# 53 edges of each chunk scattered row by row by SyncE, 24 full tiles by GpSimd

**Trace summary.** One profiled execution on the slowest core, in us unless ns is written; L12 is line 12 of the kernel. 1 busy time (PEld: TensorE's weight loads), 2 busy tenths in 40 slices (PEclk: granted clock), 3 DMA queues, 4 the chain that ended last, 5 costly groups with the idle time before them and its releaser, 6 DMA issues.

```text
span 4182.5 us, 86513 instructions
## 1 busy us (share of the span) xinstructions
PE 2945.1 (70%) x19988; PEld 2213.7 (53%) x19988; DVE 2474.7 (59%) x10126; ACT 1835.6 (44%) x5913; POOL 3047.7 (73%) x3143
## 2 busy tenths in 40 slices
PE   5677668876666666666666678777886777768757
PEld 3455446654444444444444456666665555546645
DVE  5466438863333333333343368888885777748867
ACT  4444444454444444444444444444444444443435
POOL 5777777777777777777777777777777777777740
PEclk8577558865555555555555578888886888858878
DMA  7899974411111111111111143433322333224434
GB/s 297 334 381 376 344 276 119 119 26 26 25 26 26 26 26 26 26 26 26 25 26 26 47 116 105 119 107 118 105 80 67 85 95 94 66 61 122 126 91 135
DMA packets 410045, 454.49 MB, mean 109 GB/s; under 512 B 65003, under 2 KB 381461, under 8 KB 409621
## 3 DMA queue, kind: packets, MB, share of 16 engines
q1 hardware_dynamic: 309876, 401.37, 29.2%
q0 software_dynamic: 100000, 51.40, 5.1%
HBM read 221.50 MB, written 231.02 MB: 108 GB/s over the span
## 4 chain that ended last, share of the span: by engine, by line
POOL 47%; issue 22%; DVE 12%; PE 10%; DMA 7%; POOLq 1%; ACT 1%; DVEq 1%; SPq 0%; ACTq 0%
POOL sorted_rows L443 47%; DVE peak_ps L819 4%; DMA sorted_rows<-edges,position 4%; PE misc_ps L535 3%; DMA edges<-in_edge_attr 3%; PE start_ps L504 2%; DVE raised L802 2%; PE place_ps L508 1%; DVE picked L748 1%; PE same_ps L477 1%; DVE raised L831 1%; PE place_ps L510 1%; DVE hot_owner L739 1%; ACT start_sb L627 1%; PE same_ps L480 1%
## 5 line engine op out<-in xcount | busy, mean ns | idle before, releaser
L443 POOL DMA_INDIRECT sorted_rows<-edges,position x3125 | 3038.8, 972 | 982.6 <-issue 937.3
L508 PE MATMUL place_ps<-start_sb,lent 98*128 98x128 bf16 x3125 | 858.9, 275 | 968.0 <-DVE rank_f L748 965.0
L627 ACT ACTIVATE start_sb<-start_ps 98x128 bf16<-98x128 f32 x3125 | 867.5, 278 | 1210.3 <-PE place_ps L510 597.0
L748 DVE CUSTOM_DVE_ANT_0 picked<-place_ps,hot_owner 128x128 bf16<-128x128 f32 x3125 | 864.4, 290 | 411.3 <-PE place_ps L510 356.7
L504 PE MATMUL start_ps<-hot_owner,hot_block 128*98 128x128 bf16 x3125 | 945.6, 303 | 176.1 <-ACT start_sb L627 133.8
L508 PEld LDWEIGHTS place_ps<-start_sb,lent 98*128 98x128 bf16 x3125 | 390.5, 125 | 1064.7 <-DVE rank_f L748 1045.1
L510 PE MATMUL place_ps<-hot_owner,lent 128*128 128x128 bf16 x3125 | 873.7, 280 | 0.0
L504 PEld LDWEIGHTS start_ps<-hot_owner,hot_block 128*98 128x98 bf16 x3125 | 470.7, 151 | 756.0 <-ACT start_sb L627 631.8
L760 DVE SCALAR_TENSOR_TENSOR position<-rank_c,src_f 128x5 int32<-128x5 f32 x625 | 104.0, 166 | 1182.4 <-DMA sorted_rows<-edges,position 1142.1
L480 PE MATMUL same_ps<-lent 98*128 98x128 bf16 x3125 | 706.0, 285 | 0.0
L648 ACT ACTIVATE lent<-hot_t_ps 98x256 bf16<-98x256 bf16 x625 | 239.8, 384 | 1018.6 <-PE hot_t_ps L464 1017.9
(11 more groups left out here) (84 smaller groups left out, 1732.2 us busy)
## 6 DMA issues: line engine op xcount, KB each, us to landing
sorted_rows<-zeros SPq DMA_DIRECT2D x110, 1568.0 KB, 17.1
win<-sorted_rows SPq DMA_DIRECT2D x56, 1344.0 KB
edges<-in_edge_attr SPq DMA_DIRECT2D x625, 80.0 KB
sorted_rows<-edges,position POOLq DMA_INDIRECT x3125
win<-sorted_rows SPq DMA_DIRECT2D x28, 1008.0 KB
win<-sorted_rows SPq DMA_DIRECT2D x14, 1680.0 KB
win<-sorted_rows SPq DMA_DIRECT2D x14, 1568.0 KB
win<-sorted_rows SPq DMA_DIRECT2D x14, 896.0 KB
```

What stands on the lines that cost most here:

```text
L443: nc.gpsimd.indirect_dma_start(out=rows[:, :], out_offset=bass.IndirectOffsetOnAxis(ap=position[:, t:t + 1], axis=0), in_=edges[:, k, j * ...
L508: nc.tensor.matmul(place_slot(j), hot_block_t[:, slot, j * P:(j + 1) * P], start_sb[:, j, :], start=True, stop=False)
L627: nc.scalar.activation(start_sb[:, j, :], start_ps[0:BLOCKS, 0:P], ACT.Copy)\
L748: nc.vector.tensor_tensor_reduce(out=picked[:, j, :], in0=place_slot(j), in1=hot_owner[:, t, :], scale=1.0, scalar=0.0, op0=ALU.mult, op1= ...
```

**Old kernel.**

- time, median of 3 runs: 4179.75 us (4178.98 to 4181.17)
- span of the profiled execution: 4182.5 us
- GpSimd (POOL) busy: 3047.7 us, 73%
- TensorE (PE) busy: 2945.1 us, 70%
- VectorE (DVE) busy: 2474.7 us, 59%
- ScalarE (ACT) busy: 1835.6 us, 44%
- chain of waits that ended last, GpSimd at L443: 47% of the span
- chain, "issue": 22% of the span
- first and last scatter start: 40.6 and 4030.1 us

**Computes.**

```python
N = 12500
row = edge_index[0]                      # src
seg_sum = segment_sum(edge_attr, row, N)
seg_max = segment_max(edge_attr, row, N)
cnt = segment_sum(ones, row, N)
seg_mean = seg_sum / maximum(cnt, 1.0)
seg_max = where(cnt > 0, seg_max, 0.0)
h = concatenate([seg_sum, seg_max, seg_mean, u[batch]], axis=1)   # batch is all zeros
h = relu(h @ W1 + b1)
out = x + (h @ W2 + b2)
```

**Modification.** There are 128 chunks. A chunk has 24 full tiles (3072 in all), loaded and scattered as before (the last group of a chunk has four tiles), and 53 further edges in a 25th tile whose other rows are marked with node number -1. The last group's positions still cover five tiles. SyncE loads the 53 edges into a buffer of their own, stores their 53 positions to device memory, loads them into registers in four parts (13 or 14 each), and issues one transfer of one row for each edge. It does this for a chunk while it loads the next one. The third segment has 60 chunks instead of 57.

```diff
-SEGMENTS = [(4, 8, 1), (13, 14, 1), (57, 36, 3), (24, 18, 2), (17, 15, 1), (10, 12, 1)]
+SEGMENTS = [(4, 8, 1), (13, 14, 1), (60, 36, 3), (24, 18, 2), (17, 15, 1), (10, 12, 1)]
...
-    CHUNKS = TILES // CHUNK
-    assert EDGES == P * CHUNK * CHUNKS
+    CHUNKS = sum(s[0] for s in SEGMENTS)
+    TILES = CHUNKS * CHUNK
+
+
+    WIDE = CHUNK - 1
+    SENT = [GROUP] * (GROUPS - 1) + [GROUP - 1]
+    WIDE_EDGES = P * WIDE * CHUNKS
+    SIDE = (EDGES - WIDE_EDGES) // CHUNKS
+    assert 0 < SIDE <= P and EDGES == (P * WIDE + SIDE) * CHUNKS
+    PARTS = GROUPS - 1
+    PART = [(SIDE * k // PARTS, SIDE * (k + 1) // PARTS) for k in range(PARTS)]
...
             def load_group(c, at, k):
-                sp.dma_start(edges[:, k, :], edge_view[:, bass.ds((at * CHUNK + k * GROUP) * FEAT, GROUP * FEAT)])\
+                sp.dma_start(edges[:, k, 0:SENT[k] * FEAT],
+                             edge_view[:, bass.ds((at * WIDE + k * GROUP) * FEAT, SENT[k] * FEAT)])\
                     .then_inc(edges_loaded[k], 16)
+
+            def fetch_side(c, at, second):
+
+                if not second:
+                    for k, (a, z) in enumerate(PART):
+                        sp.wait_ge(side_sent[k], (c - 1) * (16 * (z - a)))
+                        sp.sem_inc(side_begun, 1)
+                sp.dma_start(side_edges[:, :], edge_side_view[:, bass.ds((at - 1) * FEAT, FEAT)])\
+                    .then_inc(side_loaded, 16)
+                sp.wait_ge(position_ready, c * GROUPS)
+                sp.dma_start(kept[0:SIDE, :], position[0:SIDE, WIDE:CHUNK]).then_inc(side_kept, 16)
+
+            def send_side(c, k):
+
+                a, z = PART[k]
+                if k == 0:
+                    sp.wait_ge(side_loaded, c * 16)
+                    sp.wait_ge(side_kept, c * 16)
+                    sp.sem_inc(side_begun, 1)
+                sp.load(side_at[0:z - a], kept[a:z, :].rearrange("n o -> o n"))
+                for p in range(a, z):
+                    row = sp.snap(side_at[p - a], min_val=0, max_val=PLANES * PLANE - 1)
+                    sp.dma_start(rows[bass.ds(row, 1), :], side_edges[p:p + 1, :]).then_inc(side_sent[k], 16)
...
                     for k in range(GROUPS):
                         if n != 0:
-                            sp.wait_ge(edges_sent[k], c * (16 * GROUP))
+                            sp.wait_ge(edges_sent[k], c * (16 * SENT[k]))
                         load_group(c, at, k)
                         if done is not None:
                             fill(at * FILLS + (BASE[1] - FILLS + k), done)
                             if k == GROUPS - 1:
                                 fill(at * FILLS + (BASE[1] - 1), done)
+                        if n != 0:
+                            if k == 0:
+                                fetch_side(c, at, n == GROUPS)
+                            else:
+                                send_side(c, k - 1)
...
-                run_chunks(sp, q, SP_LEAD, chunk)
-
+                run_chunks(sp, q, SP_LEAD, chunk, begin=2)
+
+                fetch_side(q * CHUNKS + CHUNKS, CHUNKS, False)
+                for k in range(PARTS):
+                    send_side(q * CHUNKS + CHUNKS, k)
...
                             pool.sem_inc(group_begun, 1)
-                            for j in range(GROUP):
+                            for j in range(SENT[k]):
                                 t = k * GROUP + j
                                 nc.gpsimd.indirect_dma_start(
...
                     if not begin:
-                        dve.wait_ge(edges_sent[slot], c * (16 * GROUP))
+                        dve.wait_ge(edges_sent[slot], c * (16 * SENT[slot]))
+                        if slot == GROUPS - 1:
+                            dve.wait_ge(side_kept, c * 16)
```

More of the change, by code:

```diff
@@ L28, with build @@
 assert BASE[-1] <= PLANES
-def build(nc, x, src, edge_attr, u, w1, b1, w2, b2, out, rows):
+def build(nc, x, src, edge_attr, u, w1, b1, w2, b2, out, rows, kept):
     P = 128
@@ L36, in build @@
     assert -(-NODES // P) == BLOCKS
-    TILES = EDGES // P
     GROUP = 5
@@ L89, in build @@
     assert HALF_LAST * 2 == depth[LAST]
-    src_view = src.rearrange("(p t) -> p t", p=P)
-    edge_view = edge_attr.rearrange("(p t) f -> p (t f)", p=P)
+    src_view = src[0:WIDE_EDGES].rearrange("(p t) -> p t", p=P)
+    edge_view = edge_attr[0:WIDE_EDGES, :].rearrange("(p t) f -> p (t f)", p=P)
+    src_side_view = src[WIDE_EDGES:EDGES].rearrange("(p c) -> p c", p=SIDE)
+    edge_side_view = edge_attr[WIDE_EDGES:EDGES, :].rearrange("(p c) f -> p (c f)", p=SIDE)
     ctx = ExitStack()
@@ L116, in build @@
         raised = sb("raised", [P, 2, DEPTH, COLS], FP32)
-        src_i = win[:, 0, :, :].rearrange("p r n -> p (r n)")[:, 0:TILES].bitcast(I32)
+        src_i = win[:, 0, :, :].rearrange("p r n -> p (r n)")[:, 0:WIDE * CHUNKS].bitcast(I32)
+        src_side_i = win[0:SIDE, 1, :, :].rearrange("p r n -> p (r n)")[:, 0:CHUNKS].bitcast(I32)
+        owner_i = win[:, 0, :, :].rearrange("p r n -> p (r n)")[:, 0:TILES].bitcast(I32)
         owner = raised[:, 0, :, :].rearrange("p r n -> p (r n)")[:, 0:TILES]
@@ L137, in build @@
         edges = sb("edges", [P, GROUPS, GROUP * FEAT], FP32)
+        side_edges = sb("side_edges", [SIDE, FEAT], FP32)
         shift = sb("shift", [BLOCKS, SEGS, P], FP32)
@@ L211, in build @@
         group_begun = sem("group_begun")
+        side_loaded = sem("side_loaded")
+        side_kept = sem("side_kept")
+        side_begun = sem("side_begun")
+        side_sent = [sem(f"side_sent{k}") for k in range(PARTS)]
         win_loaded = [sem(f"win_loaded{h}") for h in range(2)]
@@ L284, in pair_at, with run_chunks @@
                     q * STEPS + (r * (parts[s] * pair_steps[s]) + (step_base[s] + j * pair_steps[s])))
-        def run_chunks(eng, q, lead, chunk):
+        def run_chunks(eng, q, lead, chunk, begin=1):
             for s in range(SEGS):
                 a, z = first[s], first[s + 1]
-                ahead = lead if s > 0 else 1
+                ahead = lead if s > 0 else begin
                 for c in range(a, a + ahead):
@@ L310, in _ @@
             sp.dma_start(src_i, src_view).then_inc(src_loaded, 16)
+            sp.dma_start(src_side_i, src_side_view).then_inc(src_loaded, 16)
+            side_at = [sp.alloc_register(f"side_at{k}") for k in range(max(z - a for a, z in PART))]
             def fill(plane, done):
@@ L365, in chunk @@
                             load_half(of, f + h, r, h)
+                    if n == first[0] * GROUPS:
+                        sp.wait_ge(first_filled, q * (ranks[0] * 16) + ranks[0] * 16)
+                    if n == first[1] * GROUPS:
+                        sp.wait_ge(early_filled, q * (EARLY * 16) + EARLY * 16)
+                    if n == first[2] * GROUPS:
+                        sp.wait_ge(middle_filled, q * (MIDDLE * 16) + MIDDLE * 16)
+                    if n == first[3] * GROUPS:
+                        sp.wait_ge(late_filled, q * (REMAIN * 16) + REMAIN * 16)
+                    if n in [c * GROUPS for c in first[0:4]]:
+                        sp.sem_inc(side_begun, 1)
                     if n == first[3] * GROUPS:
@@ L370, in _ @@
                     fill(BASE[0] + r, first_filled)
-                run_chunks(sp, q, SP_LEAD, chunk)
+                run_chunks(sp, q, SP_LEAD, chunk, begin=2)
+                fetch_side(q * CHUNKS + CHUNKS, CHUNKS, False)
+                for k in range(PARTS):
+                    send_side(q * CHUNKS + CHUNKS, k)
                 for k in range(GROUPS):
-                    sp.wait_ge(edges_sent[k], q * (CHUNKS * 16 * GROUP) + CHUNKS * 16 * GROUP)
+                    sp.wait_ge(edges_sent[k], q * (CHUNKS * 16 * SENT[k]) + CHUNKS * 16 * SENT[k])
+                for k, (a, z) in enumerate(PART):
+                    sp.wait_ge(side_sent[k], q * (CHUNKS * 16 * (z - a)) + CHUNKS * 16 * (z - a))
                 def load_last(f):
@@ L610, in _ @@
             end = end_register(act, "act_end")
-            act.wait_ge(split_done, 3)
+            act.wait_ge(split_done, 5)
             nc.scalar.activation(owner_2[:, :, :], owner.unsqueeze(2).to_broadcast([P, TILES, 2]), ACT.Copy)\
@@ L717, in _ @@
             dve.sem_inc(sum_folded, 2)
-            dve.wait_ge(src_loaded, 16)
-            nc.vector.tensor_copy(src_f[:, :], src_i).then_inc(split_done, 1)
+            src_cols = src_f[:, :].rearrange("p (c t) -> p c t", t=CHUNK)
+            nc.vector.memset(src_cols[:, :, WIDE:CHUNK], -1.0).then_inc(split_done, 1)
+            dve.wait_ge(src_loaded, 32)
+            nc.vector.tensor_copy(src_cols[:, :, 0:WIDE], src_i.rearrange("p (c t) -> p c t", t=WIDE))\
+                .then_inc(split_done, 1)
             dve.wait_ge(split_done, 1)
-            nc.vector.tensor_scalar(src_i, src_f[:, :], -(BLOCKS - 1) / 2, 1.0 / BLOCKS, ALU.add, ALU.mult)\
+            nc.vector.tensor_copy(src_cols[0:SIDE, :, WIDE:CHUNK], src_side_i.unsqueeze(2)).then_inc(split_done, 1)
```

(14 more changed lines are left out.)

**After the run.** The changed kernel takes 7651.14 us (median, 7646.44 to 7657.45) against 4180.46 us before: 1.83 times the time, 95% interval 1.8274 to 1.8325. The prediction was 4595 us, 4110 to 5200.

What follows compares the result with a forecast made beforehand. The prediction took SyncE's list, 33.1 us a chunk against GpSimd's 30.5, as the bound: 111 x 33.1 + 17 x 43 for chunks with fills + 190 outside the scatters = 4595 us, range 4110 to 5200.

Steps and rivals of the forecast that it cites:

- That SyncE would set the pace: Scatter stage: SyncE's list for a chunk, 33.1 us, exceeds GpSimd's 30.5 us; chance of slower 0.65.
- The register loads: SyncE's list: four loads from memory a chunk at 1.2 us each, 4.8 us.
- The bounds from the rows: Profile rows limiting one register load: an issue, 0.24 us, and the landing of a tiny load, 4.8 us.
- The row transfers: SyncE's list: 53 one-row transfers a chunk at an estimated 0.38 us each, 20.1 us.
- The round trips: SyncE's list: two waits a chunk, rows out before buffer refill and positions stored before reading, 2.2 us each, 4.4 us.
- The wait for rows sent: One of SyncE's two round trips: rows out before their buffer is refilled, 2.2 us a chunk.
- The fill stage: 17 chunks with plane fills: six more issues up to 1.04 us, round trips queued behind fills; 43 us a chunk.
- The loads of plane windows: SyncE's later chunks: no term of their own; all 111 chunks without fills were put at 33.1 us.
- The 67 us from 53 fewer scatters: GpSimd's scatter stage: removing 53 scatters at 1.272 us each saves 67 us.
- the case that SyncE's work hides under GpSimd: Rows at 0.30 us, register loads under 1 us: SyncE needs under 29 us a chunk; 4114 us, chance of faster 0.32.
- 190 us outside the scatters: Time outside the scatter stage: 206 us before, of which some 15 are stalls, so 190 us stay.

Runs made afterwards that it cites:

- GpSimd's part alone: Changed kernel with 128 chunks and 3072 scatters but none of SyncE's side work (edge load, position store, register loads, row transfers): 4152.87 us, ratio 0.9931.

**Why the prediction was wrong.**

The main cause of 7651 us instead of 4180 us is that SyncE, which issues the loads of the edges in order, got a list of 53.5 us a chunk in the quiet stage (the chunks without fills and without loads of plane windows) where GpSimd needs 30.5 us. Register loads (19.9 us) and row transfers (22.3 us) are the two large items. With the register loads taken out alone the kernel took 5131.0 us, 2520 less; with 4 instead of 53 row transfers a chunk it took 4938.6 us, 2712 less; with both taken out 4287.2 us. In the chain of waits SyncE's queue has 68% of the span and GpSimd 0%.

- **That SyncE would set the pace: right.** The prediction said that the time is slower if SyncE's list exceeds 30.5 us a chunk, and put it at 33.1 us. The mechanism is what the runs show; the size is not.
- **The register loads: the step that failed.** The prediction gave four loads of 13 or 14 registers 1.2 us each, 4.8 us a chunk, with no term for the number of registers. They measured 3.77 to 5.59 us each, 19.9 us a chunk: 15.1 of the 20.4 us by which the chunk was longer than forecast. With each load cut in two, the halves took 3.03 and 2.37 us (medians): the cost goes mostly by the register, 2682.2 us / 6784 = 0.40 us on average, 53 times a chunk. The bounds from the rows were 0.24 to 4.8 us a load, and a value near the low end was chosen without a reason. The upper bound, 19.2 us a chunk, would have given 33.1 + 14.4 = 47.5 us; the mean load, 2682.2 / 512 = 5.24 us, lay above even that bound. The Trainium skill, DMA: Bandwidth & Descriptors, section Latency and other measured facts, gives a tensor load a floor of about 600 ns; the traces do not contradict it as a floor (the shortest load of 13 registers took 1132 ns from on-chip memory, 1906 ns from device memory), but none of the loads comes near it.
- **The row transfers: about right, by some luck.** They were estimated at 0.24 us for the store and 0.14 us for the gap behind it, and measured at a pitch of 0.42: 22.3 instead of 20.1 us a chunk. The 0.14 had no row behind it; the one gap read from the trace was 0.20 us, which would have given 0.44.
- **The round trips: too small.** Estimated at 4.4 us a chunk, measured at 7.0 us in the quiet stage for the positions alone, and 12.6 to 13.5 us in the fill stage. The wait for rows sent, the other of the two, cost almost nothing (0.2 us in all).
- **The fill stage: right in kind, too small.** 43 us a chunk was forecast; one chunk measured 67.0 us and the 17 of them 65.4 on average. The four register loads of that chunk, 21.3 us, are the largest part of the difference.
- **The loads of plane windows: a term put at nothing.** From the second segment on SyncE also loads windows of planes. The prediction gave these chunks the length of the quiet ones. From 4200 to 7400 us GpSimd has 1286 instructions, at 24 a chunk 53.6 chunks, or 59.7 us a chunk instead of 53.5: 53.6 x 6.2 = 332 us. Which part of a window load makes the 6 us was not tried.
- **The 67 us from 53 fewer scatters: too large.** With GpSimd's part alone the kernel took 4152.9 us, 27 us less than before; waits for edges to land rose from 7.0 to 63.7 us. So the 4114 us forecast for the case that SyncE's work hides under GpSimd were not to be had either, even with none of that work. With the load of the 53 edges and the store of their positions added, and neither register loads nor row transfers, the kernel took 4287.2 us, 134 us more. In the chunks with fills the positions then take 17 us to land and a chunk 40.7 us: that round trip alone makes SyncE the pace there.

The prediction's sum (111 chunks without fills, 17 with, and 190 us outside the scatters) with the lengths as they were measured gives 111 x 53.5 + 17 x 67.0 + 190 = 7268 us. Most of the 383 us to 7651 are the 332 us of the chunks with window loads.

**What to carry to other kernels.**

Before work is moved to an engine that seems to wait all the time, add up its whole list for one period against the period of the engine that it feeds, with every item multiplied by its count: registers, not load instructions, and rows, not parts. The gain here was bounded by 67 us (27 as measured) and the new list had 53 register values and 53 row transfers a chunk, so that 0.1 us more on a single one of these items is already 128 x 53 x 0.1 = 678 us. Where the bounds from the rows lie a factor of twenty apart (0.24 to 4.8 us here), the forecast has to be made at both ends, and the range has to hold both. Here not even that would have done: with the upper bound the sum is 111 x 47.5 + 17 x 57.4 + 190 = 6438 us, because the bound was the landing of one tiny transfer and not of 13 values.

**What the runs showed of the hardware that was not expected.**

- A load into registers from device memory took 5.35 us for 13 values (median), about 0.41 us a value; cut in two it took as long in the third and fourth load of a chunk, 2.4 us longer in the first and 1.0 us shorter in the second. From on-chip memory it took 2.88 us, 0.22 us a value. The first load of a chunk is short from either memory: 3.50 us where the second took 5.39, and 1.43 where it took 3.30 (means). Why is open.
- Storing 53 positions of four bytes took 7.0 us to land in device memory, 1.9 us in one partition of on-chip memory, in a quiet stage and with the same loads ahead of it. Behind plane fills the store to device memory took 12.6 to 13.5 us, and 17 us in the kernel without register loads and rows.

```profile
3018.11 0.25 SPq L347
3018.48 1.91 DMA kept_sb<-position
3020.46 1.18 SPq L359
```

This is the chain of the kernel that keeps the positions on chip: 1.91 us where the changed kernel has 6.97. Here too the load right behind it is the short one (1.18 us; the next took 2.87).

- A one-row transfer with its address in a register occupied SyncE's queue 0.23 us, and a series of them ran at 0.42 us each: the two address instructions (0.044 and 0.029 us) and the gaps cost nearly as much as the issue.
